# Reordering the last unit's layer 1 of a macaron network with a gated state-space scan

## The diff under test

In words, all of it concerning layer 1:

- For unit 3, the statistics task of the scan and of the second router begins while the last four steps of the task before it are still being given out ("beside"). Their squares go into a buffer of 16 blocks (`XB[1]`) instead of a ring of four. In the scan's statistics the odd blocks are copied to bf16 by ScalarE instead of DVE.
- For unit 3, TensorE computes two of the four blocks of the x projection beside the sums, block by block.
- For routers 6 and 7, tiny activations (`act_table`) load the table for `Ln` and for `Sigmoid` ahead of their inputs; likewise for `Ln` in the scan's normalisation and `Exp` in its softplus.
- In every router the broadcast factor (`CD`, then `CB`) is computed before the factors `FX`. Routers 6 and 7 let DVE read it from PSUM.
- In every scan, `XAB` (bf16) is written by ScalarE's silu directly, softplus comes before the silus of `z`, and these stand between the first and the second exponential. `B` and `C` are projected before `delta` is spread over the heads.
- For unit 3, the first four output blocks are accumulated as each block of `y` arrives.
- The last unit is stored by SyncE, block by block, instead of by GpSimd in four pieces.
- Banks of PSUM are assigned anew for unit 3.

```diff
@@ background
-        for task in self.tasks:
+        early, done = None, 0
+        for i, task in enumerate(self.tasks):
...
+            made = begin(task) if early is None else early
+            steps = task.n + (task.p.get("pe", 0) if pe else 0)
+            nxt = self.tasks[i + 1] if i + 1 < len(self.tasks) else task
+            beside = nxt.p.get("beside", 0) if nxt is not task else 0
+            first, early, done = done, None, 0
+            for z in range(first, steps):
+                next(made, None)
+                if steps - z <= beside:
+                    if early is None:
+                        early = begin(nxt)
+                    next(early, None)
+                    done += 1
                 yield
                 slot += 1
@@ stats
+            p["tail"] = kw.get("U") == 3 or kw.get("F") == 7
...
+            if p["tail"]:
+                p["beside"] = 4
@@ pe_st
+            sq, c = self.squares(p, d)
+            t.matmul(b5[:], self.ONES[:], sq[:, c:c + TC],
                      start=(d == 0), stop=(d == 15)).then_inc(self.s_lst, 1)
+            if p["tail"]:
+                for b in range(2):
+                    mm = t.matmul(xps[b][:], xw[b][:, d * 128:(d + 1) * 128],
+                                  XB[:, d * TC:(d + 1) * TC], start=(d == 0), stop=(d == 15))
@@ pe_f
+        b7 = self.bank(7, *((self.s_cbs, F + 1) if F < 6 else (self.s_fadd, 16 * F + 16)))
+        t.wait_ge(self.s_fc, NC * F + 27)
+        t.matmul(b7[:], self.ONEF[:], self.CD, start=True, stop=True).then_inc(self.s_cb, 1)
         b6 = self.bank(6, self.s_mz, F + 1)
...
-        b7 = self.bank(7, self.s_cbs, F + 1)
-        t.matmul(b7[:], self.ONEF[:], self.CD, start=True, stop=True).then_inc(self.s_cb, 1)
@@ pe_a
+            if U == 3 and e == 0:
+                pss = [self.bank(d, self.s_aadd, 16 * U + d + 1) for d in range(4)]
+                for kc in range(4):
+                    t.wait_ge(self.s_yb, 4 * U + kc + 1)
+                    for d in range(4):
+                        mm = t.matmul(pss[d][:], w[:, d * 512 + kc * 128: d * 512 + (kc + 1) * 128],
+                                      self.YB[:, kc], start=(kc == 0), stop=(kc == 3))
@@ act_st
+                if p["role"] == "a" and p["tail"] and d % 2:
+                    s.activation(self.XB[p["XB"]][:, d * TC:(d + 1) * TC],
+                                 X[:, d * TC:(d + 1) * TC], AF.Copy).then_inc(self.s_xba, 1)
@@ act_table
+        self.s.activation(self.DUM, self.ONEF[:, 0:1], func)
@@ act_f
+        if F >= 6:
+            self.act_table(AF.Ln)
         s.wait_ge(self.s_fc, NC * F + 5)
...
+        if F >= 6:
+            self.act_table(AF.Sigmoid)
+        s.wait_ge(self.s_fc, NC * F + 18)
         s.activation(self.G, self.Z, AF.Sigmoid).then_inc(self.s_g, 1)
         yield
         yield
+        s.wait_ge(self.s_cb, F + 1)
+        s.activation(self.CB, self.ps[7][:], AF.Copy).then_inc(self.s_cbs, 1)
         s.wait_ge(self.s_ex, F + 1)
         s.activation(self.MMX, self.ps[6][:], AF.Copy).then_inc(self.s_mz, 1)
@@ act_a
-        for b in range(4):
-            s.wait_ge(self.s_zt, 4 * U + b + 1)
-            s.activation(self.ZS[:, b], self.TM[:, (b % 2) * TC:(b % 2 + 1) * TC],
-                         AF.Silu).then_inc(self.s_z, 1)
...
+        if U == 3:
+            self.act_table(AF.Exp)
...
+            if b == 0:
+                for z in range(4):
+                    s.wait_ge(self.s_zt, 4 * U + z + 1)
+                    s.activation(self.ZS[:, z], self.ZT[z], AF.Silu).then_inc(self.s_z, 1)
@@ pool_out
+        if u == 3:
+            return
@@ sp
+        for d in range(16):
+            q.wait_ge(self.s_fadd, 16 * 7 + d + 1)
+            q.dma_start(out=dr["res_out"][d * 128:(d + 1) * 128, 3 * TC:4 * TC],
+                        in_=self.X[0][:, d * TC:(d + 1) * TC]).then_inc(self.s_fin[d // 4], 16)
```

More of the change, by code:

```diff
@@ L165, in memory @@
         self.DL = ws[0:32, 7436:7948]
+        self.SP = self.SQF[0:32, 0:512]
+        self.ZT = [self.TM[:, 0:512], self.TM[:, 512:1024], ws[:, 6156:6668], ws[:, 6668:7180]]
         self.AU = ws[:, 0:544].rearrange("p (g c) -> p g c", g=4)
@@ L198, in semaphores @@
         self.s_out = [S(f"out{c}") for c in range(4)]
+        self.s_fin = [S(f"fin{c}") for c in range(4)]
         self.s_gate, self.s_up, self.s_silu = S("gate"), S("up"), S("silu")
@@ L294, in stats @@
                            S=self.nstat, guard=list(self.guard), **kw))
-            return T_[-1].p
+            p = T_[-1].p
+            p["tail"] = kw.get("U") == 3 or kw.get("F") == 7
+            p["xb0"] = 16 * p["kx"] - (8 if kw.get("F") == 7 else 0)
+            p["sb"] = (0, 1) if kw.get("U") == 3 else (6, 7)
+            if p["tail"]:
+                p["beside"] = 4
+            return p
         self.guard = []
@@ L302, in ln @@
             T_.append(Task("lnn", start, 1 + 16 // dpn, pe=-1, L=L[name], X=X, XB=XB, dpn=dpn,
-                           free=free, added=p["added"], k=p["k"], ks=p["ks"], S=p["S"]))
+                           free=free, added=p["added"], k=p["k"], ks=p["ks"], S=p["S"],
+                           sb=p["sb"], tail=False))
             self.guard = [(self.s_xn, 16 * L[name] + 16)]
@@ L355, in background, with squares, copied, xpb @@
                 slot += 1
[L356 to L359, removed]
+            made = begin(task) if early is None else early
[10 more added lines that the diff above has]
+                    done += 1
                 yield
                 slot += 1
-            assert made is None or next(made, self) is self, task.kind
+            assert next(made, self) is self, task.kind
+    def squares(self, p, d):
+        if p["tail"]:
+            return self.XB[1], d * TC
+        return self.SQ, ((16 * p["k"] + d) % 4) * TC
+    def copied(self, p, d):
+        if p["role"] == "a" and p["tail"]:
+            if d % 2:
+                return self.s_xba, d // 2 + 1
+            return self.s_xb, p["xb0"] + d // 2 + 1
+        return self.s_xb, p["xb0"] + d + 1
+    def xpb(self, U, b):
+        return self.ps[(2, 3, 4, 5)[b] if U == 3 else 4 + b]
+    def zpb(self, U, b):
+        return self.ps[(6, 7, 2, 3)[b] if U == 3 else 4 + b]
+    def fob(self, F, d):
+        return 4 + (d % 3 if F >= 6 else d % 4)
     def w_pe(self):
@@ L519, in pe_st @@
             return
-        b4 = self.bank(6, self.s_vt, p["S"] + 1)
-        b5 = self.bank(7, self.s_vt, p["S"] + 1)
+        b4 = self.bank(p["sb"][0], self.s_vt, p["S"] + 1)
+        b5 = self.bank(p["sb"][1], self.s_vt, p["S"] + 1)
+        if p["tail"]:
+            xw = [self.w_pe(), self.w_pe()]
+            xps = [self.bank(2 + b, self.s_xe, 13 + b) for b in range(2)]
         second = p["role"] == "ln" and p["L"] == 1
@@ L550, in pe_fst @@
                 t.wait_ge(self.s_sq, i + 1)
+                sq, c0 = self.squares(p, d)
                 for g in range(4):
-                    c = (i % 4) * TC + g * 128
-                    mm = t.matmul(bs[g // 2][:, 280 + g % 2:281 + g % 2], self.SQ[:, c:c + 128],
+                    c = c0 + g * 128
+                    mm = t.matmul(bs[g // 2][:, 280 + g % 2:281 + g % 2], sq[:, c:c + 128],
                                   self.ONES[:, 0:1], start=(d == 0 and g % 2 == 0), stop=False)
                 mm.then_inc(self.s_lst, 1)
[L556 to L560, removed]
+            if d % grp == grp - 1:
+                if d // grp % (8 // grp) == 0:
+                    w = self.w_pe()
+                for b in range(d - grp + 1, d + 1):
+                    kk = b % 8
+                    t.wait_ge(*self.copied(p, b))
                     for g in range(4):
@@ L566, in pe_fst @@
                                       stop=(b == 15 and g % 2 == 1 and not p["added"]))
-                mm.then_inc(self.s_ah, 1)
+                if d % 8 == 7:
+                    mm.then_inc(self.s_ah, 1)
             if d % dps == dps - 1 and d < 15:
@@ L642, in pe_a @@
         for b in range(4):
+            if U == 3 and b < 2:
+                if b:
+                    yield
+                continue
             w = self.w_pe()
-            ps = self.bank(4 + b, self.s_xe, 4 * U + b + 1)
+            ps = self.bank(4 + b if U < 3 else 2 + b, self.s_xe, 4 * U + b + 1)
             for k in range(NK):
                 if b == 0:
-                    t.wait_ge(self.s_xb, 16 * p["kx"] + k + 1)
+                    t.wait_ge(self.s_xb, p["xb0"] + k + 1)
                 mm = t.matmul(ps[:], w[:, k * 128:(k + 1) * 128], XB[:, k * TC:(k + 1) * TC],
@@ L691, in pe_a @@
             mm.then_inc(self.s_pc, 1)
+            ps = self.bank(4 + (3 * b) % 4, self.s_b2, i + 1)
+            t.wait_ge(self.s_d1, U + 1)
+            t.matmul(ps[:], self.EHN[:, b * 128:(b + 1) * 128], self.DL,
+                     start=True, stop=True).then_inc(self.s_db, 1)
             yield
@@ L694, in pe_a @@
             w = self.w_pe()
+            if U == 3 and e == 0:
```

(102 more changed lines are left out.)

88 lines of the change are left out of this document (39 added, 49 removed).

## What the kernel has to compute

```python
# layer 0
x = x + 0.5 * ffn0(layernorm(x))          # silu(gate) * up, 8192 wide, then down
x = x + attn0(layernorm(x))               # tanh(x @ B.T) @ C.T + D * x
x = x + 0.5 * ffn0(layernorm(x))
# layer 1
x = x + 0.5 * router(layernorm(x))
x = x + ssm(layernorm(x))
x = x + 0.5 * router(layernorm(x))

def router(x):      # 8 experts, rank 8
    x_diff = (x - mean_diff[n]) / norm(x - mean_diff[n])
    score = ((select_weight[n] @ x_diff) ** 2).sum()
    gate = sigmoid(slope[n] * (score - center[n]))
    scale, idx = gate.max(), gate.argmax()
    return (1 - scale) * x + scale * (bias[idx] + degen[idx] @ (update[idx] @ (x - debias[idx])))

def ssm(h):
    x, z = h @ W_in_x.T, h @ W_in_z.T     # 512 wide each
    x_act = silu(causal_conv4(x) + conv_b)
    dt, B, C = split(x_act @ W_param.T)   # 128, 512, 512
    delta = softplus(dt @ W_dt.T + b_dt)  # 32 heads
    h[t] = exp(-delta * exp(A_log)) * h[t-1] + delta * B * x_act
    y = (C * h + D * x_act) * silu(z)
    return y @ W_out.T
```

## Where the time went without the edit

| what | us |
|---|---|
| median of the 2 timed runs | 6404.92 |
| lowest and highest of them | 6256.57, 6553.26 |
| the profiled execution's own time | 6067.35 |
| its span, slowest core | 6065.6 |
| TensorE busy in that span | 5934.5 (98%) |
| DVE busy | 1857.4 (31%) |
| ScalarE busy | 715.4 (12%) |
| GpSimd busy | 635.8 (10%) |

### Profiler output for the unedited kernel

The page is one execution under the profiler, slowest core; times in us unless marked ns, Lnnn a source line. Parts: engine busy times, 40 slices in busy tenths (PEclk is TensorE's granted clock), DMA queues, the critical chain, the costliest instruction groups (busy, mean ns, idle before and its releaser), DMA issues.

```text
span 6065.4 us, 75457 instructions; the slowest of 8 cores (6062.3 to 6065.6 us)
## 1 busy us (share of the span) xinstructions
PE 5934.5 (98%) x27849; PEld 2708.5 (45%) x27849; DVE 1857.4 (31%) x2927; ACT 715.4 (12%) x1139; POOL 635.8 (10%) x625
## 2 busy tenths in 40 slices
PE   7999999999999999999999999999999999999986
PEld 3444444444444444444444444444444444444442
DVE  4322211115211274111542315421471111542126
ACT  1100000001000021001220111200120001120012
POOL 0011111102000021001211112110120001211001
PEclk8999999999999999999999999999999999999997
DMA  7788888974454445444446444464444444445432
GB/s 195 150 167 167 170 165 168 170 162 141 151 177 153 153 146 180 153 152 151 148 148 202 152 151 145 146 207 153 150 146 153 153 153 153 144 150 177 153 121 69
DMA packets 280596, 946.72 MB, mean 156 GB/s; under 512 B 29794, under 2 KB 34530, under 8 KB 278498
## 3 DMA queue, kind: packets, MB, share of 16 engines
q1 hardware_dynamic: 236194, 794.91, 40.0%
q0 software_dynamic: 43760, 146.43, 15.3%
q10 hardware_dynamic: 288, 0.56, 0.0%
HBM read 936.65 MB, written 138.58 MB: 177 GB/s over the span
## 4 chain that ended last, share of the span: by engine, by line
PE 94%; DVE 3%; issue 2%; ACT 1%; POOL 0%; DMA 0%; DVEq 0%; SPq 0%; ACTq 0%; POOLq 0%
PE ps L434 28%; PE ps L426 28%; PE ps L469 22%; PE ps L454 7%; PE ps L498 1%; PE ps L483 1%; PE ps L702 1%; PE ps L648 1%; PE ps L657 1%; DVE XB L984 1%; PE ps L563 1%; POOL X L1385 0%; PE ps L636 0%; DMA X<-res_in 0%; DVE TM L992 0%
## 5 line engine op out<-in xcount | busy, mean ns | idle before, releaser
L426 PE MATMUL ps<-XB,WR 128*128 128x512 bf16 x8192 | 1855.4, 379 | 5.4 <-DVE XB L984 4.7
L434 PE MATMUL ps<-XB,WR 128*128 128x512 bf16 x8192 | 1852.8, 379 | 0.0
L469 PE MATMUL ps<-H,WR 128*128 128x512 bf16 x6144 | 1336.5, 379 | 0.0
L426 PEld LDWEIGHTS ps<-XB,WR 128*128 128x128 bf16 x8192 | 801.5, 98 | 975.0 <-issue 17.9
L434 PEld LDWEIGHTS ps<-XB,WR 128*128 128x128 bf16 x8192 | 801.8, 98 | 967.4 <-issue 1.7
L885 DVE TENSOR_TENSOR H<-TG,ps 128x512 bf16<-128x512 f32 x512 | 352.1, 688 | 2773.8 <-PE ps L434 2725.7
L469 PEld LDWEIGHTS ps<-H,WR 128*128 128x128 bf16 x6144 | 599.9, 98 | 722.3 <-issue 2.4
L899 DVE SCALAR_TENSOR_TENSOR X<-ps,X 128x512 f32<-128x512 f32 x640 | 441.3, 691 | 1193.9 <-PE ps L469 938.0
L733 ACT ACTIVATE TG<-ps 128x512 f32<-128x512 f32 x512 | 305.1, 597 | 4033.7 <-PE ps L426 4026.3
L454 PE MATMUL ps<-H,WR 128*128 128x512 bf16 x2048 | 444.1, 379 | 0.6 <-DVE X L899 0.6
L1370 POOL TENSOR_TENSOR VT<-VT,SQF 128x512 f32<-128x512 f32 x252 | 347.1, 1378 | 246.9 <-ACT SQF L761 224.4
(11 more groups left out here) (181 smaller groups left out, 1647.0 us busy)
## 6 DMA issues: line engine op xcount, KB each, us to landing
WR<-wgu_b SPq DMA_DIRECT2D x768, 512.0 KB, 3.3
WR<-wdn_b SPq DMA_DIRECT2D x384, 512.0 KB, 3.3
WR<-wgu POOLq DMA_DIRECT2D x128, 512.0 KB, 6.9
wgu_b<-WR SPq DMA_DIRECT2D x128, 512.0 KB, 6.2
WR<-wdn POOLq DMA_DIRECT2D x64, 512.0 KB, 7.9
wdn_b<-WR SPq DMA_DIRECT2D x64, 512.0 KB, 6.6
WR<-wxz_b SPq DMA_DIRECT2D x40, 512.0 KB, 3.4
WR<-bt_b SPq DMA_DIRECT2D x32, 512.0 KB, 3.3
```

The lines of the kernel that those rows point to most:

```text
L426: mm = t.matmul(ps[:, 0:cn], wg[:, k * 128:(k + 1) * 128], XB[:, k * TC + c0:k * TC + c0 + cn], start=(k == 0), stop=(k == NK - 1))
L434: mm = t.matmul(ps[:, 0:cn], wu[:, k * 128:(k + 1) * 128], XB[:, k * TC + c0:k * TC + c0 + cn], start=(k == 0), stop=(k == NK - 1))
L469: mm = t.matmul(ps[:, 0:cn], wd[:, ib * 128:(ib + 1) * 128], H[:, ib * TC:ib * TC + cn], start=(ib == 0), stop=(ib == 15))
```

## Expected

TensorE was taken to bound the kernel until about 5850 us, then a single engine-to-engine chain in the last 215 us. Savings of 37 us, cut to about 35, came off 6256.57 us, giving 6222 us, range 6025 to 6400 us.

## Measured

Change in run time: -0.92%.

The kernel after takes 0.9908 of the time before (95% interval 0.9891 to 0.9924), so it is 0.8 to 1.1% faster. The executions that count for this ratio took 6017.1 to 6018.5 us after, and 6067.95, 6068.71 and 6085.13 us before; between the two groups at 6018 and 6068 us lie 50 us (with 6085.13 left out the ratio would be 0.9917). The medians of all runs are 6399.03 us before and 6302.46 us after: in more than half of the executions of either kernel one die or both were granted a lower TensorE clock and took up to 1250 us longer, and the profiled execution of the kernel after is one of them (first die 6013.2 to 6015.4 us at a granted clock of 0.991 to 0.992, second die 6235.4 to 6261.4 us at 0.950 to 0.953).

A forecast was written before the change was run, and what follows sets the result against it.

The forecast's parts named there:

- the base: Whole kernel: the lower of two earlier times, 6256.57 and 6553.26 us, taken as the time before; less 35 gives 6222 us.
- a deduction of 2: Whole kernel: a slower clock and DVE queueing behind casts take some back, so 37 us become about 35 us.
- Earlier units: Units before the last: they get the reordered router and softplus too, but their matmuls cover those; nothing counted.
- The last unit's two routers: Routers 6 and 7: two table loads each leave the chain and the broadcast factor skips FX; 5 us each, 10 together.
- Copies, squares, sums and half the x projection beside the first router's additions: Last unit, first router: casts, squares and sums beside the additions save 8 us, two of four x projection blocks 6 us.
- its strongest risk: Last unit: casts and statistics delay bank-freeing additions, silus reload the table twice; if costs exceed savings, 6275 us; no separate chance.
- Squares and sums beside the second router's additions: Last unit, second router: its squares and sums run beside its additions, saving 5 us.
- the output projection started by blocks: Last unit, scan output: the output projection starts by blocks, saving 2 us.
- Softplus ahead of the silus: Last unit, scan: softplus placed before the silus saves 4 us.
- the silus between two exponentials: Scan: these silus reload the table twice; part of the case for 6275 us, without a separate chance.
- Stores by blocks: Very end of the kernel: storing the output by blocks saves 2 us.

## Looking back

### Why the prediction was wrong

The time measured is 6302.46 us as the median of all runs, and the ratio that matters is 0.9908 (0.9891 to 0.9924). The forecast was 6222 us, 35 us less than 6256.57, in a range of 6025 to 6400 us, with 0.81 on within 2%.

**The step that failed is the base.** The forecast took the lower of two timed runs, 6256.57 us, as what the kernel before needs, and subtracted 35 us. So it gave a time 2.9% below the stated median of 6404.92 us, while its text said 0.6%. Neither of the two runs showed the kernel's own time: fourteen further executions of the kernel before took 6067.6 to 7299.2 us, six of them within 2 us of 6068. The profiled execution at 6067.35 us, which the forecast saw and set aside, agrees with those six. The 35 us had to come off that, or 0.6% off the stated median. The direction was right (faster, by less than 2%). That 6302.46 us lies inside the range is luck: it is the middle of fourteen executions from 6017.1 to 7270.2 us, and the shortest ones, at 6018 us, lie below the range.

**The size was too small: 35 us forecast, 50 measured.** The main cause of the gain is the order inside the routers, where the broadcast factor is now computed ahead of the other factors. With that order alone put into the kernel before, the time fell from 6068 to 6049 us, 19 of the 50 us. Of the 50 us, 10.6 lie ahead of the last unit, where the forecast counted nothing, and 39.0 in the last unit, where it counted 37 before a deduction of 2. That these two are close is luck as well, as its terms miss in both directions:

- *Earlier units, forecast 0, because their matmuls cover the router.* Wrong. Matmuls cover only what TensorE does not itself wait for. In each of six earlier routers TensorE came to the router's first matmul 1.4 to 1.8 us too soon and waited for DVE's last step, 9.0 us in all, and the layer 0 matmuls that follow in its program did not run meanwhile. With the new order alone these waits vanish and the last layer 0 addition ends 10.7 us sooner. The forecast did not look at TensorE's waits outside the last unit.
- *The last unit's two routers, forecast 10 us for order and tables.* The stretches to the broadcast factor shrank by 6.3 and 5.5 us, 11.8 together: 3.9 and 4.2 us by the order alone, and with the early table loads taken out of the new kernel 2.6 and 1.3 us came back. The forecast had two loads in each router; the second has one. The early loads save no more than the load itself: the Trainium skill, page "ScalarE: Activation LUTs", section "What ACT_TABLE_LOAD costs", gives 1283 ns for the load and some 1380 ns more for a drain. The first figure agrees with the trace (1.28 us); the second does not show here, where ScalarE had stood idle before the load and each load left in the chain cost 1.28 us, so here the measurement decides.
- *DVE's product read from PSUM, not in the sum at all.* Worth 3.1 us in the second router and 1.7 in the first: with the factor read from SBUF again the kernel took 4 us more, DVE's product a median of 1307 ns instead of 676, and GpSimd's ten 14.7 us instead of 12.3.
- *Copies, squares, sums and half the x projection beside the first router's additions, forecast 14 us.* From the router's broadcast factor to the end of the z projection 6.4 us were saved. Behind the last addition 11.2 us were saved (37.6 to 26.4 us), near the forecast; but the additions themselves stretched from 17.8 to 22.6 us. The forecast named such a delay as its strongest risk, and took off 2 us for everything of the kind. With the statistics started only after the additions they took 14.6 us, and the whole stretch 51.7 instead of 49.0 us, so the overlap is worth 2.8 us. Three things stand in the additions' way in the trace of core 0. The first sums and projections ran at the low level of the clock, 0.43 us a matmul until 5898 us and 0.22 after (TensorE had been waiting for the router; the granted clock was 0.62 over 5883 to 5898 us and 1.00 behind; its levels are 1.2 and 2.4 GHz). They stand between the output matmuls, for which DVE waited 2.73 us at one place. And a pair of DVE's casts took 2.2 to 2.4 us beside GpSimd's products, 0.75 without. No run tells these three apart.
- *Squares and sums beside the second router's additions, forecast 5 us, and the output projection started by blocks, forecast 2.* Together 8.8 us were saved, but only 1.0 by the overlap. From the last block of y to the last addition the kernel before took 16.1 us, and 12.8 where the statistics start only after the additions; I put these 3.4 us down to the output projection that begins with each block of y, which is not shown by a run of its own. The squares' buffer of 16 blocks gave 1.5 us: with the ring of four put back, the sums ended 7.7 instead of 6.2 us after the last addition. The rest, 2.8 us, stays open; the router's sums in groups of four blocks instead of eight are the candidate.
- *Softplus ahead of the silus, forecast 4 us.* The first block of y came 5.8 us sooner, but the four blocks then took 21.4 us instead of 17.2, so 1.6 us are left. The forecast named one suspect, the silus between two exponentials, but only as a risk. The trace shows two table loads there, of which one, of 1.28 us ahead of the second exponential, is in the chain. The rest is another cost: the spread of delta is now TensorE's last step of a block, behind eight matmuls, and the chain, which before stayed on DVE for 5.74 us a block, now waits for it and for the exponential (6.1 to 7.6 us a block on core 0). No run separated the two.
- *Stores by blocks, forecast 2 us.* 7 to 8 us. With the last store put back to four pieces of 1 MB by GpSimd the kernel took 8.4 us more; a piece landed 8.3 us after its issue, against 3.1 us for 256 KB by SyncE. Nothing runs behind the last piece that could hide it. Size and issuing engine changed together.

The parts sum to about the 50 us: order 19, stores 8.4, factor from PSUM about 4.5, overlap 3.8, early tables 3.9, squares' buffer 1.5, each by a run of its own, and the rest (output by blocks, groups of four, softplus less the slower scan) about 8 by the traces alone.

### What to carry to other kernels

A wait in the busiest engine's program is not covered by the work that stands behind it there: before calling background work free, ask for that engine's own waits over the whole span, not only where it is idle. Work moved beside other work is worth what it saves behind less what it adds in front; here 10.8 less 8.0 us beside the first router. An end that nothing follows is paid in full, so its last transfer should be small. And before a time is subtracted from, several executions must agree on it; where they don't, forecast the ratio and apply it to the same number that will be compared.

### What the runs showed of the hardware

- DVE and GpSimd, each multiplying two SBUF operands of 128x512 in f32, slow each other: DVE's median went from 676 to 1307 ns, with single ones at 1755, and GpSimd's mean from 1.23 to 1.47 us. With DVE's second operand in PSUM DVE is not slowed (676 ns, at most 686), and GpSimd takes the 1.23 us. The Trainium skill, page "SBUF — State Buffer", section "Who interferes with whom", says that a DVE instruction with two SBUF inputs contends with a GpSimd instruction that reads SBUF, and that one with at most one SBUF input does not (outside DVE's two-port modes). The traces agree.
- A pair of DVE casts of 128x512 from f32 to bf16 took 2.16 and 2.37 us while GpSimd multiplied from and to SBUF, and 0.75 us in the same stretch once GpSimd had ended.
- Matmuls moved into a stretch where TensorE has been waiting run at the low level of the clock until it rises. A 128x512 matmul took 0.43 us there and 0.22 us later in the same stretch.
- A table load that ScalarE makes while another engine is in the chain costs the chain nothing; the same load in the chain costs it 1.28 us (10.4 and 11.7 us for the second router's stretch).
